# A graph network of four layers: edge ranks from whole blocks on VectorE, and pooling tiles of 125 stored nodes with a row for targets without an edge

**Trace summary.** One profiled execution on the slowest core, in us unless ns is written; L12 is line 12 of the kernel. 1 busy time (PEld: TensorE's weight loads), 2 busy tenths in 40 slices (PEclk: granted clock), 3 DMA queues, 4 the chain that ended last, 5 costly groups with the idle time before them and its releaser, 6 DMA issues. The chain is left out here.

```text
span 2395.2 us, 34818 instructions
## 1 busy us (share of the span) xinstructions
PE 2057.2 (86%) x12056; PEld 1533.8 (64%) x12056; DVE 1489.0 (62%) x2836; ACT 579.6 (24%) x1195; POOL 1312.3 (55%) x1302
## 2 busy tenths in 40 slices
PE   1888899899799998999858688789998889999994
PEld 1777788788699997888846355337554465544353
DVE  8998811103745447434353569994679975579875
ACT  0001100000455443555453322232110022110015
POOL 1777777776777777777000336743557433356421
PEclk9968999999899999999978899999999999999997
DMA  8671035334455553655421567874667634556512
GB/s 333 274 241 55 2 111 165 123 99 144 127 159 147 141 138 94 156 149 146 123 57 44 171 242 263 316 276 139 213 222 249 221 103 137 184 193 230 181 34 69
DMA packets 163627, 387.40 MB, mean 162 GB/s; under 512 B 45792, under 2 KB 70634, under 8 KB 160270
## 3 DMA queue, kind: packets, MB, share of 16 engines
q1 hardware_dynamic: 114622, 320.27, 40.1%
q0 software_dynamic: 48848, 65.06, 9.9%
HBM read 256.00 MB, written 129.21 MB: 161 GB/s over the span
## 5 line engine op out<-in xcount | busy, mean ns | idle before, releaser
L1925 PE MATMUL bank<-o_ring,h_parts 128*128 128x392 bf16 x3600 | 666.3, 333 | 71.3 <-DVE XA L1260 42.6
L718 POOL DMA_INDIRECT rings<-pool_in,list_src x408 | 407.4, 999 | 454.5 <-DVE rings L1272 248.5
L1925 PEld LDWEIGHTS bank<-o_ring,h_parts 128*128 128x128 bf16 x3600 | 330.9, 98 | 382.5 <-DVE XA L1260 91.4
L1260 DVE TENSOR_TENSOR XA<-bank,XA 128x784 f32<-128x784 f32 x456 | 439.1, 968 | 122.0 <-PE bank L1925 121.0
L693 POOL DMA_INDIRECT places_and_list<-il_val,il_idx x392 | 435.3, 1110 | 139.1 <-issue 132.7
L634 POOL DMA_INDIRECT adjacency<-total,place_i x392 | 375.7, 958 | 146.9 <-issue 115.9
L1038 DVE TENSOR_TENSOR lo_ring<-a_ring,hi_ring 128x640 fp32r<-128x640 f32 x250 | 204.4, 827 | 263.7 <-ACT x_hi_ring L1472 258.9
L1783 PE MATMUL bank<-hi_ring,x_hi_ring 128*128 128x320 f32 x1000 | 232.9, 315 | 22.8 <-DVE lo_ring L1038 16.4
L1466 ACT ACTIVATE hi_ring<-a_ring 128x640 fp32r<-128x640 f32 x250 | 184.4, 738 | 222.0 <-DMA a_ring<-adjacency 197.4
L1785 PE MATMUL bank<-lo_ring,x_hi_ring 128*128 128x320 f32 x1000 | 230.4, 312 | 0.0
L1787 PE MATMUL bank<-hi_ring,x_lo 128*128 128x320 f32 x1000 | 230.1, 312 | 0.0
(11 more groups left out here) (288 smaller groups left out, 2480.9 us busy)
## 6 DMA issues: line engine op xcount, KB each, us to landing
a_ring<-adjacency SPq DMA_DIRECT2D x315, 320.0 KB
running_max<-rings SPq DMA_DIRECT2D x102, 512.0 KB, 3.5
adjacency<-AT SPq DMA_DIRECT2D x25, 1600.0 KB, 7.4
o_ring<-picks SPq DMA_DIRECT2D x50, 784.0 KB, 5.8
o_ring<-places SPq DMA_DIRECT2D x25, 784.0 KB, 7.3
picks<-o_ring SPq DMA_DIRECT2D x25, 784.0 KB, 5.2
a_ring_b<-adjacency SPq DMA_DIRECT2D x60, 320.0 KB, 5.0
rings<-pool_in,list_src POOLq DMA_INDIRECT x408, 4.1
```

Of the source, the lines that this page charges most:

```text
L718: pool.indirect_dma_start(out=g_ring[:, u, :], out_offset=None, in_=H[l], in_offset=bass.IndirectOffsetOnAxis(ap=list_src[:, t:t + 1], axis=0)
L1260: v.tensor_tensor(run, got, run, ALU.max).then_inc(chunk_free, 1)
L1925: last = pe.matmul(out[o], h_parts[:, m % H_SLOTS, part, f * P:(f + 1) * P], o_ring[:, m % O_SLOTS, cols[o]], start=l < 2 and part == 0 an ...
```

**Timings so far.**

- time, median of 3: 2397.94 us (2397.29 to 2398.77)
- the profiled execution: 2396.71 us, span 2395.2 us
- TensorE, matmuls: 2057.2 us busy, 86% of the span, 12056
- VectorE: 1489.0 us, 62%
- GpSimd: 1312.3 us, 55%
- ScalarE: 579.6 us, 24%
- DMA: 387.40 MB, mean 162 GB/s

**Reference program.**

```python
# x: (3125, 256) float32; src, dst, edge_weight: (50000,)
edge_index = stack([src, dst])
x = _layernorm(x + _L0_gnn_ref(x, edge_index, edge_weight, ...))   # segment_sum(w * (x @ W)[dst], src) + b
x = _layernorm(x + _L1_gnn_ref(x, src, dst, edge_weight, ...))     # relu([x, segment_sum(w * x[dst], src)] @ W + b)
x = _layernorm(x + _L2_gnn_ref(x, src, dst, edge_weight, ...))     # two dense layers, each with batch norm and relu
x = _layernorm(x + _L3_gnn_ref(x, src, dst, ...))

def _pool_max(h, edge_src, edge_dst):
    pooled = segment_max(h[edge_src], edge_dst, num_segments=N)
    cnt = segment_sum(ones((E,)), edge_dst, num_segments=N)
    return where((cnt > 0)[:, None], pooled, 0)

def _L3_gnn_ref(embeddings, edge_src, edge_dst, ...):
    h1 = relu(embeddings @ Wp1.T + bp1)
    p1 = _pool_max(h1, edge_src, edge_dst)
    x = relu(concatenate([embeddings, p1], axis=1) @ Wm1.T + bm1)
    p2 = _pool_max(x, edge_src, edge_dst)
    y2 = relu(concatenate([x, p2], axis=1) @ Wm2.T + bm2)
    x = _layernorm(y2 + x, ln2_g, ln2_b)
    p3 = _pool_max(x, edge_src, edge_dst)
    y3 = relu(concatenate([x, p3], axis=1) @ Wm3.T + bm3)
    return _layernorm(y3 + x, ln3_g, ln3_b)
```

**Modification.** The ranking runs on VectorE alone. The edges come in 28 blocks, where each partition holds 14 edges with their 48 neighbours before and behind. For a block, one comparison of 48 x 14 keys, one product with the weights and one sum give the total, and one more comparison and a maximum tell whether an equal edge is still to come. The counts of equal pools are no longer a tree of maxima on VectorE: TensorE sums 48 comparisons for each of four quarters. The products of the first layer's `x` run in one go, ahead of the aggregation, and their weight is loaded earlier.

The pooling tiles have 125 nodes (`SRC`) instead of 128, and their rows are loaded from the stored layer in HBM; partition 125 holds the value for a target without an edge (zero, or in the third pooling layer a large negative one). The pick matrix selects that row as any other, and the products with `absent` are gone. In the diff, lines of other parts (allocation, names of semaphores, how the inputs are laid out) are cut.

```diff
-WIDE = 2
-VIEW = WIDE + 2
-BLOCKS, RUN = 28, 7
+BLOCKS, CB = 28, 14
 S_TURNS = 4
-BATCHES = BLOCKS * RUN
-CH = WIDE * BATCHES
-CB = CH // BLOCKS
+CH = BLOCKS * CB
...
+AROUND = BACK + CB + BACK
+SRC = N // NT
+ROWS = SRC + 1
...
+        same_pool = nc.alloc_sbuf_tensor_at("same_pool", [P, 2, BACK, CH // QUARTERS], BF16, offset=place["xT"])
...
-            sp.dma_start(srcS[:, :], src_steps).then_inc(edges_in, 16)
-            sp.dma_start(dstS[:, :], dst_steps).then_inc(edges_in, 16)
-            sp.dma_start(wS[:, :], w_steps).then_inc(edges_in, 16)
+            sp.dma_start(dst_b[:, :, :], dst_blocks.rearrange("p (b e) -> p b e", b=BLOCKS)).then_inc(edges_in, 16)
+            sp.dma_start(src_b[:, :, :], src_blocks.rearrange("p (b e) -> p b e", b=BLOCKS)).then_inc(edges_in, 16)
+            sp.dma_start(w_b[:, :, :], w_blocks.rearrange("p (b e) -> p b e", b=BLOCKS)).then_inc(edges_in, 16)
...
+            def load_rows(n):
+                l, s = divmod(n, NT)
+                u = n % R_SLOTS
+                if n >= R_SLOTS:
+                    sp.wait_ge(rest_done, n - R_SLOTS + 1)
+                for c in range(SRC * s // GC, (SRC * s + SRC - 1) // GC + 1):
+                    sp.wait_ge(h_stored[c], 16 * (l + FH))
+                if n < R_SLOTS or 2 * NT <= n < 2 * NT + R_SLOTS:
+                    sp.dma_start(h_rows[SRC:ROWS, u, :], S[l][NONE_ROW:NONE_ROW + 1, :]).then_inc(rows_in[u], 16)
+                sp.dma_start(h_rows[0:SRC, u, :], H[l][SRC * s:SRC * (s + 1), :]).then_inc(rows_in[u], 16)
...
+                    if c == 0:
+                        for s in POOLS[0] + POOLS[1]:
+                            load_rows(l * NT + s)
...
+                    if at == 2 and g + 2 < NPOOL:
+                        for s in POOLS[g + 2]:
+                            load_rows(l * NT + s)
...
-            half = CH // 2
-            for h in range(2):
-                at = h * half
-                own = pool_key[:, BACK + at:BACK + at + half]
-                earlier = bass.AP(tensor=own.tensor, offset=own.offset - BACK, ap=[list(own.ap[0]), [1, BACK], [1, half]])
-                link(v.tensor_tensor(same_pool[:, :, :], own.unsqueeze(1).to_broadcast([P, BACK, half]), earlier, ALU.is_equal))
-                n = BACK // 2
-                while n >= 3:
-                    link(v.tensor_tensor(same_pool[:, 0:n, :], same_pool[:, 0:n, :], same_pool[:, n:2 * n, :], ALU.max))
-                    n //= 2
-                link(v.tensor_tensor(same_pool[:, 0, :], same_pool[:, 0, :], same_pool[:, 1, :], ALU.max))
-                link(v.tensor_tensor(rest[:, at:at + half], same_pool[:, 0, :], same_pool[:, 2, :], ALU.max))
-            v.wait_ge(pool_const, 2)
-            v.tensor_tensor_scan(rests[:, :], ones[:, 0:1].to_broadcast([P, CH]), rest[:, :], 0.0, ALU.mult, ALU.add
-                                 ).then_inc(rests_ready, 1)
+            piece = CH // QUARTERS
+            for q in range(QUARTERS):
+                own = pool_key[:, BACK + q * piece:BACK + (q + 1) * piece]
+                earlier = bass.AP(tensor=own.tensor, offset=own.offset - BACK, ap=[list(own.ap[0]), [1, BACK], [1, piece]])
+                if q >= 2:
+                    v.wait_ge(quarter_summed, q - 1)
+                v.tensor_tensor(same_pool[:, q % 2, :, :], own.unsqueeze(1).to_broadcast([P, BACK, piece]), earlier, ALU.is_equal
+                                ).then_inc(quarter_ready, 1)
...
+            link(v.scalar_tensor_tensor(out=key_b[:, :, :], in0=dst_b[:, :, :], scalar=float(NP), in1=src_b[:, :, :], op0=ALU.mult, op1=ALU.add))
+            v.tensor_copy(by_block(key[:, :]), key_b[:, :, BACK:BACK + CB])
+            v.wait_ge(quarter_summed, QUARTERS)
+            link(v.tensor_scalar(rest[:, :], bank[POOL_COUNTS][:, 0:CH], 1.0, None, ALU.min))
+            v.wait_ge(pool_const, 3)
+            v.tensor_tensor_scan(rests[:, :], ones[:, 0:1].to_broadcast([P, CH]), rest[:, :], 0.0, ALU.mult, ALU.add
+                                 ).then_inc(rests_ready, 1)
+            link(v.tensor_copy(by_block(bank[KEYS][:, 0:CH]), key_b[:, :, BACK:BACK + CB]))
...
-            link(v.tensor_copy(w_own[:, :, 0], wS[:, :]))
-            link(v.tensor_tensor(part[:, :], wS[:, :], w_own[:, :, 0], ALU.subtract))
-            link(v.tensor_copy(w_own[:, :, 1], part[:, :]))
-            link(v.tensor_tensor(part[:, :], part[:, :], w_own[:, :, 1], ALU.subtract))
-            link(v.tensor_copy(w_own[:, :, 2], part[:, :]))
-            v.tensor_copy(w_before[:, :, 0:3], w_own[:, :, 0:3]).then_inc(small_ready, 1)
-            def compare(i):
-                v.wait_ge(rows_ready, i + 1)
-                if WIDE * i + WIDE > EQS:
-                    v.wait_ge(summed, WIDE * i + WIDE - EQS + 1)
-                for u in range(WIDE):
-                    t = WIDE * i + u
-                    v.tensor_scalar(same_key[:, t % EQS, :], key_rows[i % 2][:, u * P:(u + 3) * P], key[:, t:t + 1], None,
-                                    ALU.is_equal).then_inc(eq_ready, 1)
-            def set_place(g):
-                at = slice(GROUP * g, GROUP * (g + 1))
-                got = sums[g % 2][:, 0:4 * GROUP].rearrange("p (t k) -> p t k", k=4)
-                v.wait_ge(summed, GROUP * (g + 1))
-                v.tensor_reduce(total[:, at], got[:, :, 0:3], AX.X, ALU.add)
-                link(v.scalar_tensor_tensor(out=moved[:, g % 2, :], in0=got[:, :, 3], scalar=first_below[:, 0:1],
-                                            in1=aside[:, at], op0=ALU.is_ge, op1=ALU.mult))
-                v.tensor_tensor(place_i[:, at], moved[:, g % 2, :], key[:, at], ALU.add).then_inc(placed, 1)
-            LEAD = 3
-            def edges(i):
-                compare(i)
-                g, odd = divmod(WIDE * (i - LEAD) + WIDE, GROUP)
-                if odd == 0 and g:
-                    set_place(g - 1)
-            edges(0)
-            edges(1)
+            def window(X, b, first):
+                at = X[:, b, first:first + 1]
+                return bass.AP(tensor=at.tensor, offset=at.offset, ap=[list(at.ap[0]), [1, BACK], [1, CB]])
+            def rank(b):
+                at = slice(CB * b, CB * (b + 1))
+                own = bank[KEYS][:, at].unsqueeze(1).to_broadcast([P, BACK, CB])
+                by_edge = same.rearrange("p d j -> p j d")
+                link(v.tensor_tensor(same, own, window(key_b, b, BACK + 1), ALU.is_equal))
+                link(v.tensor_tensor(same, same, window(w_b, b, 1), ALU.mult))
+                link(v.tensor_reduce(others[:, :], by_edge, AX.X, ALU.add))
+                v.tensor_tensor(total[:, at], others[:, :], w_b[:, b, 0:CB], ALU.add)
+                link(v.tensor_tensor(same, own, window(key_b, b, 0), ALU.is_equal))
+                link(v.tensor_reduce(later_one[:, :], by_edge, AX.X, ALU.max))
+                link(v.tensor_tensor(moved[:, :], later_one[:, :], aside[:, at], ALU.mult))
+                v.tensor_tensor(place_i[:, at], moved[:, :], key[:, at], ALU.add).then_inc(placed, 1)
+            rank(0)
+            rank(1)
...
+            for b in range(2, BLOCKS):
+                rank(b)
...
-                v.tensor_tensor(halves(h_rest[:, n % 2, :]), rows_of(l, s), halves(h_parts[:, n % H_SLOTS, 0, :]), ALU.subtract
+                v.tensor_tensor(h_rest[0:ROWS, n % 2, :], h_rows[0:ROWS, n % R_SLOTS, :], h_parts[0:ROWS, n % H_SLOTS, 0, :], ALU.subtract
                                 ).then_inc(rest_done, 1)
             def less_mid(l, s):
                 n = l * NT + s
                 v.wait_ge(rest_done, n + 1)
                 v.wait_ge(mid_done, n + 1)
-                v.tensor_tensor(h_parts[:, n % H_SLOTS, 2, :], h_rest[:, n % 2, :], h_parts[:, n % H_SLOTS, 1, :], ALU.subtract
+                v.tensor_tensor(h_parts[0:ROWS, n % H_SLOTS, 2, :], h_rest[0:ROWS, n % 2, :], h_parts[0:ROWS, n % H_SLOTS, 1, :], ALU.subtract
                                 ).then_inc(low_done, 1)
...
+                act.activation(h_parts[0:ROWS, n % H_SLOTS, 0, :], h_rows[0:ROWS, n % R_SLOTS, :], ACT.Copy).then_inc(high_done, 1)
...
+            pe.wait_ge(ident_ready, 1)
+            for q in range(QUARTERS):
+                pe.wait_ge(quarter_ready, q + 1)
+                for d in range(BACK):
+                    last = pe.matmul(bank[POOL_COUNTS][:, q * piece:(q + 1) * piece], ident_b[:, :], same_pool[:, q % 2, d, :],
+                                     start=d == 0, stop=d == BACK - 1)
+                last.then_inc(quarter_summed, 1)
...
-            def turn_keys(i):
-                if i >= 2:
-                    pe.wait_ge(eq_ready, WIDE * (i - 1))
-                for u in range(VIEW):
-                    c = slice(WIDE * i + u, WIDE * i + u + 1)
-                    last = pe.transpose(key_rows[i % 2][:, u * P:(u + 1) * P], keyE[:, c].to_broadcast([P, P]), ident[:, :])
-                last.then_inc(rows_ready, 1)
-            def sum_step(t):
-                g, to = divmod(t, GROUP)
```

(107 more changed lines are left out.)

152 lines of the change are left out of this document (70 added, 82 removed).

**Effect.**

| | before | after |
|---|---|---|
| time, median of 4 | 2398.36 us (2397.29 to 2406.52) | 2326.05 us (2325.69 to 2326.93) |
| the profiled execution | 2396.71 us, span 2395.2 us | 2325.77 us, span 2323.9 us |
| TensorE, matmuls | 2057.2 us busy, 12056 | 1826.9 us, 9970 |
| VectorE | 1489.0 us | 1367.8 us |
| GpSimd | 1312.3 us | 1302.5 us |

The account below looks back on a forecast made before the run. It took TensorE, then VectorE too, to pace the third pooling layer, and the scatters the first layer's aggregation. Sum: 2398 - 65 (third layer) - 10 (ranking) + 2 (row loads) = 2325 us, range 2303 to 2348 us.

Parts of the forecast that it names:

- Both places that it named: The third pooling layer, expected 65 us less, and the ranking ahead of the first scatter, estimated 10 us less.
- The third layer's term: Third pooling layer: deleting the `absent` matmuls saves 327 - 261 = 66 us, rounded to 65, down to the second layer's time.
- The step that VectorE then paces the layer: Third pooling layer: it cannot fall below the second layer's 261 us, since VectorE then paces it too.
- The ranking, forecast 10 us: First layer: scatters at 1.25 us each keep the pace, so faster ranking only brings an earlier first scatter, 10 us.
- The reason given for the 10 us: Ranking: dropping the maximum trees and weight splitting, against 192 new matmuls and larger edge loads, gives 10 us.
- The row loads, forecast 2 us: Pooling layers: about 10 MB more traffic, and a store and load before each tile's split, cost 2 us.
- The strongest way to the other side: Pooling: row loads queue on SyncE, splits late 1.5 us for 60 pools, third layer gains 5: about 2415 us; slower 0.03.

**Why the prediction was right.**

The forecast was 2325 us, and 2326.05 us was measured. Both places that it named are where the gain lies; that the sum came within 1 us is luck. The third layer's term was 6 us too large, the stages behind the first scatter cost nothing where 2 us were allowed, and repeated medians of the kernel after differ by 1 us, single runs by 8. The main cause of the outcome is TensorE's time for the 320 `absent` matmuls in the third pooling layer. That layer fell from 326.8 to 268.1 us. With these matmuls alone deleted from the kernel before, the layer took 271.4 us, and the kernel 2346.04 us; with two such matmuls per chunk put back into the kernel after, the layer took 320.8 us and the kernel 2380.58 us. So TensorE's time for them carries 52.7 to 55.4 of the 58.7 us.

**The third layer, forecast 65 us.** The reasoning was that the layer is bound by TensorE (317.4 of 326.8 us busy), that 80 us of matmuls go, and that it cannot fall below the second layer, which does the same without them. The mechanism was right; the size was 6 us too large. The term of 65 us took the two layers as 327 and 261 us, but its window for the second layer began 8 us after the first pick and ended 5 us after the last; from first to last pick it had 264.4 us. And the third layer ends 7 us above the second one after the change (268.1 against 261.1 us), because it starts worse. Its rows are the last normalisation of the layer before, and GpSimd's first gather waits until they are stored. It starts 14 us after the first pick here, and 6 us after it in the second layer (second layer first):

```profile
1663.46 0.94 POOL L742 DMA_INDIRECT rings<-pool_in,list_src  x1 [14.40 <-DMA pool_in<-AT]
1986.53 0.95 POOL L742 DMA_INDIRECT rings<-pool_in,list_src  x1 [29.43 <-DMA pool_in<-AT]
```

VectorE stands before the running maxima of the gathered rows (L1277) for 12.3 us in all, 7.2 of them before the first, in a row that names no releaser; in the second layer these waits are 3.9 us. The addition of the bias (L1305) follows four of these running maxima on VectorE, and TensorE waits for it once for 8.2 us. The waits of both engines in the third layer of the kernel after (engine, line <- releaser: total us, times, longest):

```profile
PE bank L1913 <- DVE xT L1305: 11.0, 7, 8.2
PE bank L1889 <- DVE XA L1265: 7.6, 13, 1.0
```

```profile
DVE XA L1265 <- PE bank L1889: 24.9, 31, 3.5
DVE rings L1277 <- issue: 7.2, 1, 7.2
DVE rings L1277 <- DMA rings<-pool_in,list_src: 5.1, 5, 2.0
```

The kernel before had the same start (5.7 and 5.3 us at the gathers), where a full TensorE hid most of it: it waited once for 3.6 us for the bias. The step that VectorE then paces the layer is half right. VectorE is busy for 84% of it and still waits 24.9 us for picks, and TensorE, busy for 90%, waits 22.1 us for VectorE; neither is full, and they take turns.

**The ranking, forecast 10 us.** The step was that scatters of 1.25 us, 17.5 us a block, set the pace of the first layer, so that a block ranked in 5 us brings only an earlier first scatter. It was right: a block takes 4.9 us, ranking ends 119 us earlier, the first scatter starts 9.5 us earlier, and 10.6 us arrive at the first pick of the pooling. With all blocks but two ranked twice, so that ranking ended at 300 us again, the last scatter started at 545.1 us (546.2 without that) and the kernel took 2324.74 us. The reason given for the 10 us was weaker than the number. It counted on the dropped trees of maxima and the dropped weight splitting; but ranking begins only 3.7 us earlier (40.1 us instead of 43.8), as VectorE waits 9.2 us for TensorE's sums. The first positions come 14.9 us earlier (45.0 us instead of 59.9), since one block now needs 4.9 us where the batches, with the list's operations between them, needed 16 us. And 5 us of that are not used, because the first scatter does not start before 50 to 51 us, in one variant not even with its ranks done at 44.4 us and the zero fills of the adjacency that it needs at 37.0 us; why is open. With ranking held back by 9.9 us the first scatter moved by 4.6 us and the last by 4.1 us. So the 10 us were met by luck: a gain of 11 us that the reasoning left out, and a loss of 5 us that it did not know.

**The row loads, forecast 2 us.** The DMAs move 12.6 MB more, and no cost of that shows. These are the three pooling layers in each trace, from first to last pick, in us:

| kernel | layer 1 | layer 2 | layer 3 |
|---|---|---|---|
| before | 299.3 | 264.4 | 326.8 |
| before, without the `absent` matmuls | 305.6 | 264.3 | 271.4 |
| after | 301.7 | 261.1 | 268.1 |
| after, once more | 300.7 | 261.9 | 269.9 |
| after, `x` loaded later | 299.2 | 260.3 | 269.4 |
| after, ranking held back | 298.7 | 260.5 | 270.0 |
| after, most blocks ranked twice | 295.1 | 262.9 | 268.0 |
| after, two more matmuls per chunk | 299.6 | 260.8 | 320.8 |

The first layer varies by 6 to 7 us between traces of the same pooling code, so the 2 us that it grew by in the two main traces say nothing. The second layer is 1.4 to 4.1 us shorter with the new tiles in every trace. In the kernel before TensorE waited there 1.8 us for its own last chunks, which the change drops; no run isolated the rest. The strongest way to the other side was that the loads would come late behind the waits of the one SyncE queue. It did not happen: they are issued two pools ahead, and TensorE waits only 3.5 us in the third layer for row parts (L1299), as in the second. The 2415 us forecast for that case do not follow from its terms: they are 2325 us and 60 times 1.5 us, in which the third layer would still gain 35 us; with a gain of only 5 us there the sum is 2445 us.

**What to carry to other kernels.**

Before work is taken off an engine, find a stage that does the same without that work: it gives the floor, here within 6 us, when the busy times alone would have promised 77 us. Measure both stages from the same event to the same event. Where another engine feeds the stage at a fixed rate, as the scatters did at 1.25 us each, speed upstream buys only an earlier start, and how early the feeding engine can start is a question of its own.

**What the runs showed of the hardware.**

TensorE's granted clock was lower where it waited, and no cost of that shows at the end. Between 100 and 180 us, with 17 us of matmuls in 80, the kernel after shows a granted clock of 0.50, which is 1.2 GHz, and the 28 matmuls with the first layer's weight that fall there take 674 ns each, instead of 411 ns for all 100 of them in the kernel before, where they ran from 200 to 299 us between the ranks. Over the first 600 us the mean granted clock is 0.79 instead of 0.93. The first aggregation nevertheless ends 45.1 us behind the start of the last scatter, where it ended 44.7 us behind it before, so the slower clock cost nothing that arrives there.

An idle time whose row names a releaser can still have another cause: the idle 12.63 us before the first scatter were put down to VectorE's positions, which had been done for 5.6 us.
